# Query buffer zeroed by ScalarE and VectorE instead of by transfers, loads in order of use, one stack copy, and ScalarE rounding the values

## The chip, the core and the metric

The kernel runs on one core of a Trainium2 chip. The metric is the device time of one execution in microseconds (us), inputs and outputs in HBM. The engines named below are TensorE (PE), VectorE (DVE), ScalarE (ACT), GpSimd (POOL) and SyncE (SP), which here only issues transfers. Before the change: 224.24 us, median of 3 runs (221.9 to 224.44).

## What is computed

A transformer block with cross-attention and a mixture of experts, on 32 sequences of 64 tokens with 128 channels (2048 tokens):

```
x = x + xattn(layernorm(x), ctx, ctx)        # 16 heads of 8 channels, rotary q and k
x = x + ffn(layernorm(x))

xattn: q, k, v = x@Wq.T, ctx@Wk.T, ctx@Wv.T;  q, k rotated;  softmax(q k^T / sqrt(8)) v;  @Wo.T
ffn:   p = softmax(x@gate_w.T)               # 16 experts in 4 groups
       s = p + gate_b; the 2 groups with the largest sum of two best s; in them the 2 best s
       y = sum over the 2 experts of p_e * ((silu(x@We1_e + be1_e) * (x@We3_e + be3_e)) @ We2_e + be2_e)
       z = (silu(x@ws1 + bs1) * (x@ws3 + bs3)) @ ws2 + bs2
       return y + z
```

All experts are computed for all tokens; the two kept weights gate them.

## The kernel before

Tokens are cut into T = 16 tiles of 128 (two sequences each), in G = 4 groups of TG = 4 tiles. Accuracy near fp32 is had by splitting operands in a high part and a low part (the rest) and adding three products: `Vh`/`Vl` for the values, `ex` for q and k, `x2h`/`x2l`, `Gh`/`Gl`, `wh`/`wl`.

Every engine runs the same loop over steps `s`. The table LAG says for each operation how many steps behind tile 0 it runs, so that tile i has it at step i + LAG; the order inside a step is the order of the calls in the loop. One tile's way through the front:

- step i: `project` (PE, L999), four products of q, k, v into one of PB = 4 PSUM banks;
- i+1: `rotate` (DVE, L763), `hi_values` and `lo_values` (DVE, L783 and L791, round the values to fp16 and take the rest), `add_rotated` (POOL, L481);
- i+2: `hi_parts` (ACT, L590, two casts of q and k); i+3: `lo_parts` (POOL, L488, two subtractions);
- i+4: `turn_stacks` (PE, eight transposes); i+5: `store_stacks` (ACT, L577, one copy of the query stack into `stq`, one of the key stack into `stk`);
- i+14: `maxima` (PE, L1030) and `find_max` (DVE, L799, two reductions); after the fourth tile of a group `turn_m`, `negate_m`;
- i+21: `scores` (PE, L1056), `exps` and `hi_probs` (ACT); i+24: `lo_probs` (POOL, L524).

`weights` (ACT and POOL) splits the three expert weights at i = 0, 3, 6 and the router's at 9. Once a group, `norm_stats` (DVE) and `deviations` (POOL) make the reciprocal standard deviations that `rotate` needs.

`QM` holds the queries of a group spread over four row blocks (HQ = 4 heads), zero elsewhere; it has QR = 3 slots. SP's queue fills it: `load_qm(g)` copies four row blocks out of `stq`, `move_m(g)` puts in the negated maxima. Its zeros come from transfers: ScalarE clears `stk[:, 2:4]` (L569), and six transfers of 128x4096 fp16 copy that into `QM` (L423); the loads of groups 2 and 3 stand between them, and all of `load_qm` behind them. ScalarE also clears all of `Vh` and `Vl`.

Behind the attention there are 36 units (4 chunks of 512 tokens, each the shared expert and 8 pairs of experts), unit u at steps u + 41 (`up`, `silu`, `gated`) to u + 45. `up` makes two products into a pair of banks; the second waits for `gated` of the unit two before. The weights are routed in three rounds (ROUTE: groups 0; 1; 2 and 3). Each round has six parts, `route` 0 to 5, on VectorE between the other work; each part is a chain of small instructions.

## Time and profile before

| | |
|---|---|
| median of 3 runs | 224.24 us (221.9 to 224.44) |
| the profiled execution | 224.49 us |
| its span | 222.6 us |
| busy: PE, DVE, ACT, POOL | 176.3, 159.6, 139.8, 137.0 us |
| moved by DMA | 24.32 MB |

The span is what the hardware profiler saw between the first and the last instruction; a share of busy time is an average over stretches with different limits, so the waits are read stretch by stretch. "[idle before <-releaser]" is how long the engine stood still before an instruction and what ended it. An instruction on ScalarE or VectorE may start before the one ahead of it has ended, so a price in a row of work is read from start to start. PEclk is the granted TensorE clock as a share of 2.4 GHz.

### The profile page before, as it was taken

What the parts mean: (1) busy time and instruction counts of PE and PEld (TensorE: products, weight loads), DVE (VectorE), ACT (ScalarE), POOL (GpSimd) and SP (SyncE); (2) the same over time, 40 slices, a digit from 0 to 9 for tenths busy, and PEclk for the clock granted to TensorE, in tenths of its full rate; (3) what the DMA queues carried; (4) which work ended last, traced back from release to release, by engine and by line L of the source; (5) the groups of instructions that cost most, each with busy time, mean ns of one, the idle gap of its engine ahead of it and who ended that gap; (6) DMA issues with size and microseconds to landing.
All of it is one profiled execution on the core that took longest, in us unless ns stands there. A gap on an engine that the chain in (4) does not pass through costs nothing.

```text
span 222.6 us, 4647 instructions
## 1 busy us (share of the span) xinstructions
PE 176.3 (79%) x1538; PEld 138.9 (62%) x1538; DVE 159.6 (72%) x453; ACT 139.8 (63%) x276; POOL 137.0 (62%) x167
## 2 busy tenths in 40 slices
PE   1397885687797977786769799946899999999972
PEld 0396775576466755564658568824667868886850
DVE  4089996596698997559887986999666376556741
ACT  8516895595798999989136644932535664655531
POOL 0648999957199999999833254423445645646460
PEclk9999999796999999999556999999699999999997
DMA  5999999806014000000000533121221273155401
GB/s 146 316 381 417 417 412 187 136 6 94 0 31 76 4 0 7 0 3 0 4 0 6 147 92 123 24 85 63 94 97 47 75 213 120 28 147 182 144 1 47
DMA packets 29958, 24.32 MB, mean 109 GB/s; under 512 B 18976, under 2 KB 23600, under 8 KB 29168
## 3 DMA queue, kind: packets, MB, share of 16 engines
q1 hardware_dynamic: 29936, 24.05, 36.4%
q8 instruction: 12, 0.20, 0.4%
q14 instruction: 10, 0.08, 0.1%
HBM read 14.40 MB, written 1.18 MB: 70 GB/s over the span
## 4 chain that ended last, share of the span: by engine, by line
PE 36%; DVE 23%; POOL 15%; SPq 9%; DMA 8%; issue 5%; ACT 3%; POOLq 1%; DVEq 0%
PE ps L1147 9%; PE ps L1149 8%; PE ps L1148 8%; POOL shared L529 8%; SPq L404 5%; DMA xs<-in_x 3%; DMA QM<-stq 3%; DVE mx L807 2%; DVE ps L937 2%; PE ps L1193 2%; DVE G L944 2%; POOL rstd L536 2%; DVE yt L825 2%; PE ps L1043 2%; DMA QM<-mneg 1%
## 5 line engine op out<-in xcount | busy, mean ns | idle before, releaser
L547 POOL TENSOR_TENSOR Gl<-G,Gh 128x512 fp32r<-128x512 f32 x36 | 46.6, 1293 | 48.8 <-ACT Gh L692 25.8
L683 ACT ACTIVATE sil<-ps,pb 128x512 f32<-128x512 f32 x36 | 24.8, 689 | 24.9 <-PE ps L1149 24.6
L529 POOL TENSOR_TENSOR shared<-shared 128x1024 f16<-128x1024 f32 x16 | 34.1, 2134 | 6.7 <-ACT shared L641 6.4
L937 DVE SCALAR_TENSOR_TENSOR ps<-ps,pb,sil 128x512 f32<-128x512 f32 x32 | 24.2, 757 | 18.7 <-POOL Gl L547 9.3
L692 ACT CAST Gh<-G 128x512 fp32r<-128x512 f32 x36 | 22.1, 615 | 14.6 <-DVE G L944 12.5
L807 DVE TENSOR_REDUCE mx<-ps 128x8 f32<-128x512 f32 x32 | 20.8, 688 | 6.9 <-PE ps L1043 6.7
L944 DVE TENSOR_TENSOR G<-ps,W 128x512 f32<-128x512 f32 x32 | 22.1, 692 | 4.0 <-DMA W<-c_rows 3.0
L633 ACT ACTIVATE shared<-ps 128x512 f32<-128x512 f32 x32 | 17.8, 597 | 3.8 <-POOL shared L529 1.7
L1147 PE MATMUL ps<-x2h,w3h 128*128 128x512 f32 x36 | 14.7, 410 | 6.3 <-DVE G L944 5.4
L1043 PE MATMUL ps<-stk,QM 128*128 128x64 f16 x256 | 13.2, 200 | 4.9 <-DMA QM<-stq 3.5
L641 ACT CAST shared<-shared 128x1024 f16<-128x1024 f32 x16 | 16.7, 1045 | 0.5
L602 ACT CAST ex<-rs 128x256 f16<-128x256 f32 x32 | 11.6, 419 | 8.0 <-POOL rs L486 8.0
L1011 PE MATMUL ps<-pa,cT 128*128 128x256 f32 x32 | 12.2, 470 | 5.2 <-DMA xT<-in_xT 5.2
L1147 PE MATMUL ps<-x2h,w1h 128*128 128x512 f32 x36 | 16.1, 448 | 0.0
L1026 PE MATMUL ps<-ident,ex 128*128 128x128 f16 x128 | 10.8, 233 | 6.3 <-POOL ex L497 6.3
L1043 PEld LDWEIGHTS ps<-stk,QM 128*128 128x128 f16 x256 | 10.1, 102 | 9.3 <-DMA QM<-stq 3.9
L1147 PE MATMUL ps<-Gh,w2h 128*128 128x512 f32 x36 | 14.6, 406 | 1.4 <-POOL Gl L547 1.4
L825 DVE TENSOR_TENSOR yt<-ps,rsum 64x64 f32<-64x64 f32 x64 | 14.2, 223 | 2.0
L486 POOL TENSOR_TENSOR rs<-rt 128x256 f32<-128x256 f32 x16 | 11.6, 728 | 5.4 <-DVE rt L780 4.6
L1148 PE MATMUL ps<-x2l,w1h 128*128 128x512 f32 x36 | 14.6, 406 | 0.0
L587 ACT COPY stq<-ps 128x512 f16<-128x512 f16 x16 | 9.4, 590 | 8.0 <-DMA QM<-stq 4.6
L1149 PE MATMUL ps<-Gh,w2l 128*128 128x512 f32 x36 | 14.4, 400 | 0.0
(132 smaller groups left out, 526.6 us busy)
## 6 DMA issues: line engine op xcount, KB each, us to landing
W<-c_rows SPq DMA_DIRECT2D x64, 128.0 KB, 2.9
QM<-stk SPq DMA_DIRECT2D x6, 1024.0 KB, 10.5
QM<-stq SPq DMA_DIRECT2D x16, 128.0 KB, 3.8
shared<-in_w SPq DMA_DIRECT2D x3, 576.0 KB, 7.2
cT<-in_cT SPq DMA_DIRECT2D x4, 384.0 KB, 6.1
xs<-in_x SPq DMA_DIRECT2D x4, 256.0 KB, 7.2
xT<-in_xT SPq DMA_DIRECT2D x4, 256.0 KB, 6.5
out<-ob SPq DMA_DIRECT2D x4, 256.0 KB, 3.1
```

Source lines behind the costliest of these rows:

```text
L529: g_.tensor_tensor(Pl[:, i % 2], P32[:, i % 2], Ph[:, i % RP], ALU.subtract).then_inc(pl_ready, 1)
L547: g_.tensor_tensor(Gl[:, u % 2], G32[:, u % 2], Gh[:, u % 3].bitcast(F32), ALU.subtract) \
L683: a_.activation(sil[:, u % 2], bank(pair_of(u)[0]), ACT.Silu, bias=pb[:, B_B1 + j:B_B1 + j + 1]) \
L692: a_.copy(Gh[:, u % 3], G32[:, u % 2]).then_inc(gh_ready, 1)
L807: v_.tensor_reduce(dst, bank(6 + b).rearrange("p (s r k) -> p s r k", s=NS, r=2), X, ALU.max) \
L825: v_.tensor_tensor(dst[:, :, h2], o[rows, :, b, h2, 0:D], rr.unsqueeze(2).broadcast_to([S, NP, D]), ALU.mult) \
L937: v_.scalar_tensor_tensor(out=G32[:, u % 2] if j == JE else h3, in0=h3, scalar=pb[:, B_B3 + j:B_B3 + j + 1], in1=sil[:, u % 2], op0=ALU.ad ...
L944: v_.tensor_tensor(G32[:, u % 2], h3, W[:, v % WR], ALU.mult).then_inc(G_ready, 1)
L1043: last = t_.matmul(bank(6 + b)[:, S * n:S * n + S], two, stk[:, g, k, S * m:S * m + S], start=True, stop=True)
L1147: t_.matmul(o, wh[n][:, w], mh, start=start, stop=False)
L1148: t_.matmul(o, wh[n][:, w], ml, start=False, stop=False)
L1149: return t_.matmul(o, wl[n][:, w], mh, start=False, stop=stop)
```

## The change

Seven edits go together. (1) The six zeroing transfers go; ScalarE zeroes slots 0 and 2 of `QM` and VectorE slot 1, in ZP = 4 pieces each, of 128x1024 words. (2) Only the column of `Vh` and `Vl` that isn't overwritten is zeroed, by VectorE. (3) SP's loads are reordered: the first T0 = 2 tiles' inputs by themselves and early, the expert weights ahead of `pb`, the last two groups last. (4) `stq` and `stk` become one tensor `stacks`, stored by one copy per tile. (5) `hi_values` moves from VectorE at i+1 to ScalarE at i+2, behind the rotation; `lo_values` follows to i+2. (6) `norm_stats` and `deviations` come one step later, the splitting of weights three steps later. (7) In the last routing round, parts 2 and 3 come one step later, parts 4 and 5 two.

```diff
+ZP = 4
+T0 = 2
+PARTS = (0, T0, TG, 2 * TG, 3 * TG)
...
-    "weights_hi": 8, "hi_parts": 2, "hi_g": 42, "store_cT": 40,
+    "weights_hi": 11, "hi_parts": 2, "hi_g": 42, "store_cT": 40,
...
+    "late_route0": 0, "late_exp_logits": 0, "late_route1": 0, "late_route2": 1, "late_route3": 1,
+    "late_route4": 2, "late_route5": 2,
...
-        stk = sb("stk", [P, G, NS, TG * P], F16)
+        stacks = sb("stacks", [P, 2 + G, NS, TG * P], F16)
+        stq, stk = stacks[:, 0:2], stacks[:, 2:2 + G]
...
+            late = [0, 0, LAG["late_" + what]]
+            return [r for r, (g, n) in enumerate(ROUTE) if s - LAG[what] - late[r] == TG * (g + n) - 1]
...
             sp.dma_start(pa[:, A_Q:A_T], pack_a[:, A_Q:A_T]).then_inc(loaded_q, 16)
-            sp.dma_start(xs[:, 0:TG], x_v[0]).then_inc(loaded_x[0], 16)
             sp.dma_start(pa[:, 0:A_Q], pack_a[:, 0:A_Q]).then_inc(loaded_a, 16)
-            load_tiles(0)
+            load_tiles(0, T0)
+            load_x(0)
             sp.dma_start(pa[:, A_T:A_N], pack_a[:, A_T:A_N]).then_inc(loaded_t, 16)
-            load_tiles(1)
+            load_tiles(T0, TG - T0)
+            load_tiles(TG, TG)
             for g in range(1, G):
-                sp.dma_start(xs[:, g * TG:(g + 1) * TG], x_v[g]).then_inc(loaded_x[g], 16)
+                load_x(g)
+            load_weights(0)
+            load_weights(1)
+            load_weights(2)
             sp.dma_start(pb[:], pack_b).then_inc(loaded_b, 16)
...
+            load_tiles(2 * TG, TG)
+            load_tiles(3 * TG, TG)
...
-            sp.wait_ge(zeros_ready, 1)
-            half = NS * TG * BT // 2
-            for q in range(QR):
-                for h in range(2):
-                    sp.dma_start(QM[:, q, half * h:half * h + half].rearrange("p m h q -> p (m h q)"),
-                                 stk[:, 2:4].rearrange("p g s m -> p (g s m)")).then_inc(qm_zero[q], 16)
-                if CR + q < G:
-                    load_tiles(CR + q)
...
-            a_.memzero(stk[:, 2:4].rearrange("p g s m -> p (g s m)").bitcast(F32)).then_inc(zeros_ready, 1)
-            a_.memzero(Vh_all[:].bitcast(F32)).then_inc(vh_zero, 1)
-            a_.memzero(Vl_all[:].bitcast(F32)).then_inc(vl_zero, 1)
+            def zero_qm(z):
+
+                q, part = (0 if z < ZP else 2), z % ZP
+                n = NS * TG * BT // ZP
+                a_.memzero(QM[:, q, n * part:n * part + n].rearrange("p m h q -> p (m h q)").bitcast(F32)) \
+                  .then_inc(qm_zero_act, 1)
+
+            zero_qm(0)
+            zero_qm(1)
             act.wait_ge(centered, 1)
             a_.copy(wqc[:], bank(4)[:, 0:C]).then_inc(wqc_ready, 1)
+            for z in range(2, ZP + 2):
+                zero_qm(z)
...
-                a_.copy(stq[:, g % 2, :, c], src[:, 0])
-                a_.copy(stk[:, g, :, c], src[:, 1]).then_inc(stk_ready, 1)
+                both = stacks[:, g % 2:g + 3:g + 2 - g % 2, :, c]
+                a_.copy(both, src).then_inc(stk_ready, 1)
...
+            def hi_values(i):
+
+                act.wait_ge(rot_done, 2 * (i + 1))
+                if i == 0:
+                    act.wait_ge(vh_zero, 1 + BT)
+                src = bank(i % PB)[:, 2 * C:4 * C].rearrange("p (b h w) -> p b h w", b=BT, w=D)
+                a_.copy(Vh[:, i, :, :, 0:D], src).then_inc(vh_ready, 1)
...
+            v_.memset(Vh[:, :, :, :, D], 0.0).then_inc(vh_zero, 1)
+            v_.memset(Vl[:, :, :, :, D], 0.0).then_inc(vl_zero, 1)
...
+            for z in range(ZP - 1):
+                zero_qm(z)
```

What follows are instructions in program order, each with its source line, its kind, output and input by the program's names, the output's shape, and the semaphores it waits for. On VectorE at the head, before (`BN_STATS` and `BN_AGGR` are `norm_stats`, the four rows on `rt` one `rotate`):

```order
L758 BN_STATS stat<-xs 128x6 [waits loaded_x1]
L758 BN_STATS stat<-xs 128x6 x3
L761 BN_AGGR mv<-stat 128x2 [waits stats] x4
L776 TENSOR_TENSOR rt<-ps,pa 128x128 [waits rstds,loaded_t,qkv_done]
L777 TENSOR_TENSOR rt<-ps,pa 128x128
L778 SCALAR_TENSOR_TENSOR rt<-ps,rstd,pa 128x128
L780 SCALAR_TENSOR_TENSOR rt<-ps,rstd,pa 128x128
L789 CAST Vh<-ps 128x32x8 [waits vh_zero,qkv_done]
L797 TENSOR_TENSOR Vl<-ps,Vh 128x32x8 [waits vl_zero,vh_ready]
```

And of the change, at the same place:

```order
L821 TENSOR_TENSOR rt<-ps,pa 128x128 [waits rstds,loaded_t,qkv_done]
L822 TENSOR_TENSOR rt<-ps,pa 128x128
L823 SCALAR_TENSOR_TENSOR rt<-ps,rstd,pa 128x128
L825 SCALAR_TENSOR_TENSOR rt<-ps,rstd,pa 128x128
L803 BN_STATS stat<-xs 128x6 [waits loaded_x1]
L803 BN_STATS stat<-xs 128x6 x3
L806 BN_AGGR mv<-stat 128x2 [waits stats] x4
L821 TENSOR_TENSOR rt<-ps,pa 128x128 [waits qkv_done]
```

The statistics of group 1 have moved behind the first rotation, and the cast into `Vh` is gone from VectorE.

ScalarE in the front of the change, from the last zeroed piece to the first stack copy (before, each tile had two copies of 128x4x128, into `stq` and `stk`, then the two casts into `ex`):

```order
L590 ACTIVATE QM<-QM 128x1024
L624 CAST ex<-rs 128x16x16 [waits rs_ready]
L624 CAST ex<-rs 128x16x16
L633 CAST Vh<-ps 128x32x8 [waits rot_done]
L610 COPY stacks<-ps 128x2x4x128 [waits stackT_done]
L624 CAST ex<-rs 128x16x16 [waits stackT_done,rs_ready]
```

One copy of both stacks stands where two stood, and the cast of the values has joined each tile's work.

VectorE in the last routing round, before, from the end of part 3 (`ps<-ps,pb,sil` and `G<-ps,W` are `gated` of a unit, `G<-ps,pb,sil` that of a shared unit; rows on `gt`, `tt`, `cc` are the routing):

```order
L905 TENSOR_TENSOR gt<-gt,gs 128x128 [waits routed]
L937 SCALAR_TENSOR_TENSOR ps<-ps,pb,sil 128x512 [waits sil_ready,gl_ready,H3_done,routed]
L944 TENSOR_TENSOR G<-ps,W 128x512 [waits spread_done1,U_ready]
L912 TENSOR_REDUCE tt<-gt 128x8
L913 TENSOR_TENSOR gt<-gt,tt 128x128 [waits routed]
L914 TENSOR_TENSOR gt<-gt,pb 128x128 [waits routed]
L915 TENSOR_REDUCE tt<-gt 128x8 [waits routed]
L916 TENSOR_TENSOR gt<-gt,tt 128x128 [waits routed]
L920 SCALAR_TENSOR_TENSOR gt<-gt 128x128 [waits routed]
L937 SCALAR_TENSOR_TENSOR G<-ps,pb,sil 128x512 [waits sil_ready,gl_ready,H3_done,routed]
```

And of the change, from the same place:

```order
L943 TENSOR_TENSOR gt<-gt,gs 128x128 [waits routed]
L975 SCALAR_TENSOR_TENSOR G<-ps,pb,sil 128x512 [waits sil_ready,gl_ready,H3_done,routed]
L975 SCALAR_TENSOR_TENSOR ps<-ps,pb,sil 128x512 [waits gl_ready,sil_ready,H3_done]
L982 TENSOR_TENSOR G<-ps,W 128x512 [waits spread_done2,U_ready]
L950 TENSOR_REDUCE tt<-gt 128x8
```

Parts 2 and 3 have let one more unit's `gated` pass, parts 4 and 5 two.

## Rows read from the trace of the kernel before

**Rows 1.** Chain of waits in order of time: start us, us, what.

```profile
37.86 3.51 DMA QM<-stq
...
57.47 0.41 PE ps L1070 x4
```

**Rows 2.** Timeline of the head: start us, us, engine, line, operation [idle before].

```profile
1.11 1.34 DVE L749 MEMSET ex<- 128x1536 f32 x1 [1.11 <-PEq L1283]
...
2.01 1.91 ACT L569 ACTIVATE stk<-stk 128x2048 uint32<-128x2048 uint32 x1
...
11.94 0.87 DVE L758 BATCH_NORM_STATS2 stat<-xs 128x6 f32<-128x128 f32 x4 [6.66 <-DMA xs<-in_x]
```

**Rows 3.** Groups, 8 to 57 us: busy us, mean ns of one | idle before.

```profile
L486 POOL TENSOR_TENSOR rs<-rt 128x256 f32<-128x256 f32 x16 | 11.6, 728 | 5.4 <-DVE rt L780 4.6
L602 ACT CAST ex<-rs 128x256 f16<-128x256 f32 x32 | 11.6, 419 | 8.0 <-POOL rs L486 8.0
...
L497 POOL TENSOR_TENSOR ex<-rs,ex 128x128 f16<-128x128 f32 x16 | 6.9, 429 | 0.0
...
L789 DVE CAST Vh<-ps 128x256 f16<-128x256 f32 x16 | 6.7, 416 | 0.0
...
L778 DVE SCALAR_TENSOR_TENSOR rt<-ps,rstd,pa 128x128 f32<-128x128 f32 x16 | 5.5, 341 | 0.0
...
L479 POOL TENSOR_TENSOR rstd<-mv,mhalf 128x4 f32<-128x4 f32 x3 | 3.1, 1043 | 0.3
L503 POOL TENSOR_TENSOR w1l<-shared,w1h 128x1152 fp32r<-128x1152 f32 x1 | 2.6, 2635 | 0.0
```

**Rows 4.** Timeline of ScalarE in the front.

```profile
26.78 1.17 ACT L608 CAST w1h<-shared 128x1152 fp32r<-128x1152 f32 x1
...
28.45 0.59 ACT L587 COPY stq<-ps 128x512 f16<-128x512 f16 x1
...
29.40 0.74 ACT L602 CAST ex<-rs 128x256 f16<-128x256 f32 x2
30.02 0.61 ACT L587 COPY stq<-ps 128x512 f16<-128x512 f16 x1
```

**Rows 5.** Timeline at the end of the front.

```profile
50.49 1.28 DVE L807 TENSOR_REDUCE mx<-ps 128x8 f32<-128x512 f32 x2
...
57.92 1.27 ACT L633 ACTIVATE shared<-ps 128x512 f32<-128x512 f32 x2 [0.83 <-PE ps L1070]
```

**Rows 6.** Timeline of GpSimd in the middle, two tiles running.

```profile
100.33 2.13 POOL L529 TENSOR_TENSOR shared<-shared 128x1024 f16<-128x1024 f32 x1
...
103.75 2.13 POOL L529 TENSOR_TENSOR shared<-shared 128x1024 f16<-128x1024 f32 x1
```

**Rows 7.** Windows: from:to, us; busy by engine (instructions); PEclk, DMA share, GB/s.

```profile
145.00:150.00 5.00, 1.68 (x8) 1.08 (x7) 4.66 (x12) 1.47 (x4) 1.09 (x2) 1.00 0.25 81
150.00:155.00 5.00, 3.84 (x16) 2.48 (x14) 4.62 (x11) 1.52 (x3) 2.39 (x2) 1.00 0.25 84
155.00:160.00 5.00, 3.30 (x10) 2.63 (x11) 4.14 (x7) 1.86 (x4) 2.48 (x2) 0.79 0.23 77
160.00:165.00 5.00, 5.00 (x17) 3.19 (x17) 1.96 (x4) 2.75 (x5) 1.35 (x2) 0.87 0.34 120
```

**Rows 8.** Timeline of VectorE in the last routing round.

```profile
143.72 0.26 DVE L886 TENSOR_TENSOR sums<-gt 128x96 f32<-128x96 f32 x1
...
147.59 0.76 DVE L937 SCALAR_TENSOR_TENSOR ps<-ps,pb,sil 128x512 f32<-128x512 f32 x1
...
151.60 0.75 DVE L937 SCALAR_TENSOR_TENSOR G<-ps,pb,sil 128x512 f32<-128x512 f32 x1
...
155.17 0.75 DVE L937 SCALAR_TENSOR_TENSOR ps<-ps,pb,sil 128x512 f32<-128x512 f32 x1
```

**Rows 9.** Timeline of TensorE, first product of two units running.

```profile
138.30 0.40 PE L1147 MATMUL ps<-x2h,w1h 128*128 128x512 f32 x1
...
140.37 0.40 PE L1147 MATMUL ps<-x2h,w1h 128*128 128x512 f32 x1
```

More of the change, by code:

```diff
@@ L196, in program @@
         wqc_ready = sem("wqc_ready")
-        loaded_xT = [sem(f"loaded_xT{g}") for g in range(G)]
+        loaded_xT = [sem(f"loaded_xT{n}") for n in range(len(PARTS))]
         c_kept = [sem(f"c_kept{n}") for n in range(NC)]
@@ L201, in program @@
         loaded_x = [sem(f"loaded_x{g}") for g in range(G)]
-        loaded_c = [sem(f"loaded_c{g}") for g in range(G)]
+        loaded_c = [sem(f"loaded_c{n}") for n in range(len(PARTS))]
         loaded_w = [sem(f"loaded_w{n}") for n in range(3)]
@@ L206, in program @@
         stored = [sem(f"stored{n}") for n in range(2)]
-        zeros_ready = sem("zeros_ready")
-        qm_zero = [sem(f"qm_zero{q}") for q in range(QR)]
+        qm_zero_act = sem("qm_zero_act")
+        qm_zero_dve = sem("qm_zero_dve")
         ex_zero = sem("ex_zero")
@@ L307, in round_at @@
         def round_at(s, what):
-            return [r for i in met(s, what, T) for r, (g, n) in enumerate(ROUTE) if i == TG * (g + n) - 1]
+            late = [0, 0, LAG["late_" + what]]
+            return [r for r, (g, n) in enumerate(ROUTE) if s - LAG[what] - late[r] == TG * (g + n) - 1]
         def experts_at(s, what):
@@ L397, in load_qm @@
                 if g < QR:
-                    sp.wait_ge(qm_zero[g], 16 * 2)
+                    if g == 1:
+                        sp.wait_ge(qm_zero_dve, ZP)
+                    else:
+                        sp.wait_ge(qm_zero_act, ZP if g == 0 else 2 * ZP)
                 else:
@@ L503, in weight_lo @@
                 g_.tensor_tensor(wl[n][:], wraw[n], wh[n][:].bitcast(F32), ALU.subtract).then_inc(wl_ready, 1)
-            deviations(0)
             for b in range(BT):
@@ L513, in _ @@
             pool.wait_ge(vh_zero, 1 + BT)
+            deviations(0)
             def weights(i):
@@ L579, in store_stacks @@
                 act.wait_ge(stackT_done, i + 1)
-                if i == 2 * TG:
-                    for q in range(QR):
-                        act.wait_ge(qm_zero[q], 16 * 2)
                 g, c = i // TG, slice(P * (i % TG), P * (i % TG) + P)
@@ L740, in _ @@
                     hi_parts(i)
+                for i in tile_at(s, "hi_values"):
+                    hi_values(i)
                 for u in unit_at(s, "hi_g"):
@@ L744, in _ @@
                     store_cT(n)
+                for z in met(s, "zero_qm_act", ZP - 2):
+                    zero_qm(ZP + 2 + z)
         @block.vector
@@ L752, in _, with zero_qm @@
             v_.memset(keys[:, :, 1, :, MROW], 1.0).then_inc(ex_zero, 1)
+            def zero_qm(z):
+                n = NS * TG * BT // ZP
+                v_.memset(QM[:, 1, n * z:n * z + n].rearrange("p m h q -> p (m h q)").bitcast(F32), 0.0) \
+                  .then_inc(qm_zero_dve, 1)
+            for z in range(ZP - 1):
+                zero_qm(z)
             def norm_stats(g):
@@ L781, in rotate @@
                                         in1=pairs(sin), op0=ALU.mult, op1=ALU.mult).then_inc(rot_done, 1)
-            def hi_values(i):
-                dve.wait_ge(qkv_done, i + 1)
-                if i == 0:
-                    dve.wait_ge(vh_zero, 1 + BT)
-                src = bank(i % PB)[:, 2 * C:4 * C].rearrange("p (b h w) -> p b h w", b=BT, w=D)
-                v_.tensor_copy(Vh[:, i, :, :, 0:D], src).then_inc(vh_ready, 1)
             def lo_values(i):
@@ L967, in _ @@
                     route(r, 4)
-                for i in tile_at(s, "hi_values"):
-                    hi_values(i)
                 for g in next_group_at(s, "nstats"):
@@ L991, in _ @@
                     route(r, 5)
+                for z in met(s, "zero_qm_dve", 1):
+                    zero_qm(ZP - 1)
         @block.tensor
@@ L1002, in project @@
                     pe.wait_ge(loaded_a, 16)
[L1003 to L1005 removed]
+                if i in PARTS:
+                    pe.wait_ge(loaded_c[PARTS.index(i)], 16)
+                    pe.wait_ge(loaded_xT[PARTS.index(i)], 16)
                 if i >= PB:
```

27 lines of the change are left out of this document (14 added, 13 removed).

## Prediction

> **What bounds the kernel now.** I read the chain of waits in order of time first, then the timeline at its joints. The kernel has three stretches. In the front (to about 58 us) sixteen tiles are projected, rotated and stacked; in the middle the probabilities are made; behind it come the gated units. The reader is to see in the chain that the front ends at two transfers: the first copy of the query stacks into QM, which starts at 37.86 and takes 3.51, and the moved maxima, behind which the first scores start at 57.47 [rows 1]. The first copy stands on its queue behind six zeroing transfers of 1 MB each (128 partitions of 8 KB); I hold these for the cause of its lateness. The maxima wait for VectorE's last two halves of the first four tiles, which end at 51.77 [rows 5], 5.7 us before the scores. The middle is GpSimd's alone: one tile every 3.42 us [rows 6], so what the front gains arrives there as a plain shift. The last stretch is TensorE's, except for 145 to 165: TensorE is busy 1.68, 3.84 and 3.30 of 5 us in three windows, and the granted clock is 0.79 and 0.87 in the last two [rows 7]. There VectorE has the third routing round, packed between few gated units [rows 8].
>
> **The front, part by part.** *Zeroing.* The six transfers and their 6 MB go. ScalarE zeroes 8 pieces of 1024 words, VectorE 4. ScalarE took 1.91 us for 2048 words [rows 2], so a piece is taken at 1.0 (0.96 by halves, at most 1.91). VectorE's 1536 words took 1.34, so a piece is 0.9. ScalarE loses the three old clears; its first six pieces are done near 9, under the input loads; the last two, behind tiles 0 and 1, stand where it waits for rotated tiles. VectorE's head is that 1.34, three pieces 2.7, and two columns of the value buffers (bounded by nothing and 0.5 each, as a third of the 1536 words), done near 6.5, before rows of x can be there. Cost nothing; without the cover it would be 1 to 2 us.
>
> *Head.* The first two tiles' inputs are split off, so projection can start once 0.6 MB has moved instead of 1.2. But the statistics of group 1, at 11.94 before [rows 2], now stand ahead of rotation 1 instead of rotation 0, and 2.2 MB still go ahead of their load: with two more issues I take 12.1. Rotation 0 needs x, its statistics 1.3 and GpSimd's deviations 1.3; with x landing anywhere from 6 to 9 that is over before 12.1. Rotation 1 starts at 13.4, GpSimd's deviations of group 1 are done at 14.8, the sum of tile 1 at 15.6. So the head brings little; its order only moves 1.3 us of GpSimd's work forward.
>
> *Pace.* GpSimd per tile: one sum 0.73 and two low parts of 0.43, overlapping a little: 1.64 [rows 3]. VectorE without the cast: rotation 0.9 (a multiply pair and a fused pair of 0.34, overlapping) and low values 0.4, of as many elements as the cast (0.416). ScalarE: from start to start the two stack copies take 0.95 and the two casts 0.62 [rows 4]. One copy of both halves I take at 0.95 too (at least 0.8; at most two full ones, 1.18). The cast of the values was 0.416 on VectorE; ScalarE's casts of as many elements have a mean of 0.419, 0.31 each in a row [rows 3, 4]. I take 0.31 (at most 0.42). So ScalarE goes from 1.57 to 1.88 per tile, bounds 1.7 and 2.2, and becomes the slowest engine. The Trainium skill, in "ScalarE: Activation LUTs", section "Rules for kernel authors", wants cheap elementwise work on VectorE, up to three times faster at 16 bits, and so speaks against moving this cast. The trace does not agree: the two engines' means are the same, the source being fp32 in PSUM. By the rule the cast would be three times 0.416, and the sum would be the slow rival's.
>
> *The chain.* From 15.6 the rotations 2 and 3 (VectorE has low values and its last piece between) and GpSimd's sums give low parts of tile 1 at 19.7, of tile 2 at 21.3; deviations 1.3 [rows 3]; tile 3 at 24.3. ScalarE copies its stack from 25.1. From there ScalarE is the bound: seven steps of 1.88 and two casts of weights among them (1.17 each [rows 4], 1.06 to the next start): 40.3, when the high values of tile 12 are ready. VectorE, which could have gone on near 38.7, then does: low values 0.4, twice (rotation 0.9, two maxima 1.28 [rows 5], low values 0.4), two maxima: 47.1. With 5.7 us from the maxima to the scores as before: 52.8. The weights' low parts (2.6 each [rows 3]) stand three steps later; the last two end, with the router's, at 52.9, and the first exponential needs them too. The first copy of QM has landed by 31 and holds nobody; that of group 2 is issued by 46.4, before the maxima move. So the scores' first exponential comes 4.6 us earlier than 57.92 [rows 5], at 53.3: **4.6 us**.
>
> Bounds: at 2.2 per tile ScalarE is 2.3 later, gain 2.3; at 38.7 on VectorE it is 6.2.
>
> **The third routing round.** Parts 2 and 3 (143.72 to 147.59) come one step later, parts 4 and 5 (2.5 and 2.9) two steps [rows 8]. Nothing is added; VectorE stays as busy, but it reaches gated units earlier. In times of before: unit 8 from 143.7 to 145.1 (it started at 147.59), parts 2 and 3 to 149.0, unit 9 to 149.7, unit 10 to 151.2, part 4 to 153.7, unit 11 to 155.2, part 5 to 158.1, unit 12 to 159.6. TensorE needs 2.07 us per unit when nothing is waited for (138.30 to 140.37, [rows 9]), and each unit's second product waits for the gate of two units before. Walking this through, it waits 2.05, 1.3 and 1.25 us: 4.6 together. The first three windows of [rows 7] show 6.2 idle. Gain 1.6. The slow clock cost 0.21 and 0.13 of 5 us, 1.7 us of full speed; as no single wait is as long as the 3.3 us in the first window, I take it as regained: **3.3 us** together. Bounds: 1.0 (waits hardly shorter, clock falls as before) and 4.2 (waits on GpSimd and ScalarE behind the stall go too, 0.9).
>
> **Sum.** The profiled execution took 224.5 us, of which 222.6 is span; the median is 224.24, so they stand for each other. 224.5 - 4.6 - 3.3 = **216.6**.
>
> **Rivals.**
> - *ScalarE eats the front's gain.* For it: from 1.57 to 1.88 per tile, and VectorE's low values now wait for it and TensorE's bank for them. Against: GpSimd's pace was the bound before. Front gain 0 to 2.3, say 1.2: 220.0.
> - *The routing round brings nothing.* The waits move to other units and the clock falls elsewhere. For it: VectorE's work in the stretch is the same. Against: TensorE has units to work on in between. 219.9.
> - *ScalarE as the bound, slower than before.* Place: steps 8 to 17 of the front. If copy and cast cost 0.88 us per tile more than I take (nine steps, 7.9 us), all is lost; slower by 2% needs 1.35 more. The rule above gives 0.94 more: 225.1. The nearest rows' upper ends speak for 0.34 more.
> - *More than forecast.* Both upper bounds: 224.5 - 6.2 - 4.2 = 214.1, and 213 if the head gains a us.
>
> **How the numbers follow.** Forecast 0.61; ScalarE eats the gain 0.14; routing brings nothing 0.12; slower 0.04; more 0.09. A difference under 2% cannot be told from no change here: 219.8 and 228.7 are the marks. Faster is the forecast, the last rival, and a part of the first two (0.06): 0.76. Same 0.20, slower 0.04. The range goes from 213.0 to 221.0: below from the last rival, above past the first two.
>
> **What would show it.** Right: no transfers from stk into QM; the first maxima near 36 with no wait for a transfer; ScalarE without gaps from 25 to 47; the first exponential near 53; 3.42 us per tile behind it; TensorE idle under 5 us in the routing stretch, clock near 1. Wrong: a merged copy above 1.2 or a value cast above 0.45; the first scores later than 55.5; a TensorE wait over 3 us, or a clock of a half, in the gated units.

## The result, and the profile after

The changed kernel takes 221.41 us, the median of 17 runs (219.31 to 223.64), beside 224.24 for 17 of the kernel before (221.9 to 227.72). The ratio is 0.9877, 95% interval 0.984 to 0.9915: 2.8 us less, where 7.9 were forecast, and outside the range. Times of one kernel scatter by 4 to 6 us from one execution to the next; this matters below. The ratios leave out executions that ran markedly longer and the medians don't, so a ratio is not just the quotient of two medians. The profiled execution took 221.58 us, its span is 219.8; the transfers moved 18.04 MB.

The head, timeline of the changed kernel (VectorE, GpSimd):

```profile
2.61 0.48 DVE L783 MEMSET Vh<- 128x512 f16 x1 [2.61 <-issue]
4.88 0.48 DVE L784 MEMSET Vl<- 128x512 f16 x1 [1.79 <-issue]
5.61 1.34 DVE L785 MEMSET ex<- 128x1536 f32 x1 [0.24 <-issue]
...
10.40 0.81 DVE L803 BATCH_NORM_STATS2 stat<-xs 128x6 f32<-128x128 f32 x4
...
15.18 0.26 DVE L821 TENSOR_TENSOR rt<-ps,pa 128x128 f32<-128x128 f32 x1
...
14.29 0.72 POOL L503 TENSOR_TENSOR rs<-rt 128x256 f32<-128x256 f32 x1 [1.22 <-DVE rt L825]
```

The two small column memsets take until 5.4: the first starts at 2.61, where VectorE started at 1.11 before, and 1.8 us stand empty ahead of the second. The pieces of the buffer follow, and the statistics, which before started at 4.12, start at 10.40. Rotation 1 comes at 15.18 (forecast 13.4).

TensorE has a price here that the forecast did not have. With its inputs earlier, it has projected the first four tiles by 12.33. The next needs a PSUM bank, and the first one is free only when VectorE has made tile 0's low values out of it, at 16.49. So TensorE stands still for 4.31 us, and then it runs at half clock: the granted clock is 0.50 from 18 to 24 us. Timeline of TensorE, first in the changed kernel, then in the kernel before, where the clock of these 6 us is 1.00 in this trace (the rows L1064 and L1026 are the transposes of tiles 0 and 1):

```profile
16.64 0.69 PE L1049 MATMUL ps<-pa,cT 128*128 128x256 f32 x2 [4.31 <-DVE Vl L834]
...
20.05 1.04 PE L1064 MATMUL ps<-ident,ex 128*128 128x128 f16 x8 [1.45 <-POOL ex L514]
...
23.12 1.03 PE L1064 MATMUL ps<-ident,ex 128*128 128x128 f16 x8
```

```profile
19.01 0.62 PE L1026 MATMUL ps<-ident,ex 128*128 128x128 f16 x8 [1.63 <-POOL ex L497]
...
20.73 0.62 PE L1026 MATMUL ps<-ident,ex 128*128 128x128 f16 x8
```

From one tile's transposes to the next it is 3.07 us instead of 1.72 (3.06 or 3.07 in every trace with the changed front, 1.72 to 3.06 in four with the old one). The low parts of tile 1 had been ready since 21.63. The rest of the front, same view, one wait of each kind (ScalarE, TensorE, VectorE, GpSimd):

```profile
42.52 0.38 ACT L633 CAST Vh<-ps 128x256 f16<-128x256 f32 x1
42.79 1.02 ACT L610 COPY stacks<-ps 128x1024 f16<-128x1024 f16 x1
...
35.47 0.62 PE L1064 MATMUL ps<-ident,ex 128*128 128x128 f16 x8 [1.02 <-POOL ex L514]
...
36.32 0.43 DVE L834 TENSOR_TENSOR Vl<-ps,Vh 128x256 f16<-128x256 f32 x1 [1.51 <-ACT Vh L633]
...
27.53 0.73 POOL L503 TENSOR_TENSOR rs<-rt 128x256 f32<-128x256 f32 x1 [1.47 <-DVE rt L825]
...
55.70 0.41 PE L1108 MATMUL ps<-QM,stacks 128*64 128x256 f16 x4 [0.57 <-DMA QM<-mneg]
...
56.15 1.28 ACT L663 ACTIVATE shared<-ps 128x512 f32<-128x512 f32 x2 [0.47 <-PE ps L1108]
```

The answers to [rows 1, 5]: first scores at 55.70, first exponential at 56.15, so the front gains 1.8 us, not 4.6. The first maxima come 1.7 earlier, and no transfer of the query stacks is waited for there any more (TensorE, the kernel before and the changed one):

```profile
41.42 0.72 PE L1043 MATMUL ps<-stk,QM 128*128 128x64 f16 x16 [2.21 <-DMA QM<-stq]
```

```profile
39.75 0.63 PE L1081 MATMUL ps<-stacks,QM 128*128 128x64 f16 x16
```

In this pair of traces the gain then goes. The rests of the probabilities (`lo_probs`), timeline of GpSimd, first in the changed kernel, then in the kernel before:

```profile
58.58 2.12 POOL L546 TENSOR_TENSOR shared<-shared 128x1024 f16<-128x1024 f32 x1 [2.60 <-ACT shared L671]
61.68 4.23 POOL L546 TENSOR_TENSOR shared<-shared 128x1024 f16<-128x1024 f32 x2 [0.97 <-ACT shared L671]
66.15 4.35 POOL L546 TENSOR_TENSOR shared<-shared 128x1024 f16<-128x1024 f32 x2 [0.24 <-ACT shared L671]
72.70 2.13 POOL L546 TENSOR_TENSOR shared<-shared 128x1024 f16<-128x1024 f32 x1 [0.97 <-ACT shared L671]
76.43 2.14 POOL L546 TENSOR_TENSOR shared<-shared 128x1024 f16<-128x1024 f32 x1 [0.26 <-ACT shared L671]
```

```profile
60.35 2.13 POOL L529 TENSOR_TENSOR shared<-shared 128x1024 f16<-128x1024 f32 x1 [5.88 <-ACT shared L641]
62.79 4.23 POOL L529 TENSOR_TENSOR shared<-shared 128x1024 f16<-128x1024 f32 x2 [0.31 <-ACT shared L641]
67.26 4.36 POOL L529 TENSOR_TENSOR shared<-shared 128x1024 f16<-128x1024 f32 x2 [0.24 <-ACT shared L641]
72.97 2.13 POOL L529 TENSOR_TENSOR shared<-shared 128x1024 f16<-128x1024 f32 x1
76.41 2.13 POOL L529 TENSOR_TENSOR shared<-shared 128x1024 f16<-128x1024 f32 x1
```

The lead is 1.77, 1.11, 1.11, 0.27 and 0 us. It goes in two steps, at least in these two executions. At 58.6 to 61.7 the clock is down (windows, columns as in [rows 7]); at 70 TensorE waits for group 3's query copy:

```profile
58.00:60.00 2.00, 2.00 (x21) 1.02 (x22) 0.57 (x1) 1.34 (x4) 1.42 (x1) 0.53 0.01 2
```

```profile
70.16 0.41 PE L1081 MATMUL ps<-stacks,QM 128*128 128x64 f16 x8 [1.50 <-DMA QM<-stacks]
```

The routing stretch, windows, answering [rows 7], and the last chunk's end on ScalarE (217.61 before):

```profile
145.00:150.00 5.00, 3.15 (x13) 1.98 (x11) 4.69 (x13) 1.81 (x4) 2.21 (x2) 1.00 0.27 92
150.00:155.00 5.00, 4.74 (x14) 3.83 (x15) 4.76 (x10) 2.51 (x4) 2.57 (x2) 0.66 0.37 127
155.00:160.00 5.00, 4.84 (x17) 2.50 (x15) 4.66 (x11) 1.79 (x3) 1.28 (x1) 1.00 0.17 52
160.00:165.00 5.00, 4.38 (x21) 3.61 (x22) 4.17 (x7) 3.14 (x5) 2.63 (x3) 1.00 0.28 71
```

```profile
214.78 0.69 ACT L739 ACTIVATE yo<-ps,pb 128x512 f32<-128x512 f32 x1 [2.40 <-PE ps L1187]
```

TensorE is idle for 2.9 us of 20 (forecast 4.6). That is not yet a gain, since the clock falls once all the same, to 0.66, and busy time at a lower clock is longer for the same work. From these two traces alone one would say: the routing brought 2.8 us, the front nothing (**theory A**). The rivals: the front brought it all (**B**), or each a part (**C**).

### The profile page after: what moved, and what is told of

Same layout as the page of the kernel before. It is cut to its first block, busy times and chain, and to the rows that moved or that the text cites. A ratio compares the mean times of both kernels' runs of the same rounds, so it can differ in the third digit from the quotient of the medians.

```text
span 219.8 us, 4639 instructions
## 1 busy us (share of the span) xinstructions
PE 181.8 (83%) x1538; PEld 142.5 (65%) x1538; DVE 158.8 (72%) x443; ACT 144.6 (66%) x281; POOL 137.0 (62%) x167
## 2 busy tenths in 40 slices
DMA packets 29383, 18.04 MB, mean 82 GB/s; under 512 B 18912, under 2 KB 24048, under 8 KB 29360
## 4 chain that ended last, share of the span: by engine, by line
PE 36%; POOL 21%; DVE 19%; issue 10%; DMA 5%; ACT 5%; SPq 2%; POOLq 1%; DVEq 0%; ACTq 0%
PE ps L1185 9%; PE ps L1186 8%; PE ps L1187 8%; POOL shared L546 7%; POOL rs L503 4%; POOL ex L514 2%; PE ps L1108 2%; POOL ex L512 2%; PE ps L1081 2%; DMA QM<-stacks 2%; DVE ps L975 2%; DVE yt L863 2%; DVE G L982 2%; POOL rstd L496 2%; POOL rstd L553 2%
## 5 line engine op out<-in xcount | busy, mean ns | idle before, releaser
L722 ACT CAST Gh<-G 128x512 fp32r<-128x512 f32 x36 | 22.1, 615 | 13.8 <-DVE G L982 10.4
L610 ACT COPY stacks<-ps 128x1024 f16<-128x1024 f16 x16 | 16.3, 1018 | 4.5 <-PE ps L1064 4.4
L1185 PE MATMUL ps<-x2h,w3h 128*128 128x512 f32 x36 | 15.3, 424 | 3.1 <-DVE G L975 2.1
L624 ACT CAST ex<-rs 128x256 f16<-128x256 f32 x32 | 11.5, 412 | 8.0 <-POOL rs L503 8.0
L1064 PE MATMUL ps<-ident,ex 128*128 128x128 f16 x128 | 11.6, 243 | 5.7 <-POOL ex L514 5.6
L1081 PE MATMUL ps<-stacks,QM 128*128 128x64 f16 x256 | 13.9, 205 | 2.7 <-DMA QM<-stacks 1.5
L1081 PEld LDWEIGHTS ps<-stacks,QM 128*128 128x128 f16 x256 | 10.7, 106 | 7.8 <-issue 4.8
L1187 PE MATMUL ps<-x2h,w3l 128*128 128x512 f32 x36 | 14.6, 405 | 0.0
L1186 PE MATMUL ps<-x2l,w3h 128*128 128x512 f32 x36 | 14.5, 404 | 0.0
```

The costliest lines, as they stand in the source:

```text
L722: a_.copy(Gh[:, u % 3], G32[:, u % 2]).then_inc(gh_ready, 1)
L1081: last = t_.matmul(bank(6 + b)[:, S * n:S * n + S], two, stk[:, g, k, S * m:S * m + S], start=True, stop=True)
L1185: t_.matmul(o, wh[n][:, w], mh, start=start, stop=False)
L1186: t_.matmul(o, wh[n][:, w], ml, start=False, stop=False)
L1187: return t_.matmul(o, wl[n][:, w], mh, start=False, stop=stop)
```

## Experiments: one part of the change alone

**Routing alone.** The kernel before with edit 7:

```diff
+            late = [0, 0, LAG["late_" + what]]
+            return [r for r, (g, n) in enumerate(ROUTE) if s - LAG[what] - late[r] == TG * (g + n) - 1]
```

> The kernel before with one part of the change alone: the third routing round's parts 2 and 3 one step later and its parts 4 and 5 two steps later. Theory A (the whole gain of the changed kernel, 2.8 us, is the routing's, and the earlier first exponential is given back between 58 and 76 us): about 221.4 us, 2.9 below the kernel before, first exponential still near 57.9. Rival B (the routing moves nothing and the 2.8 us are the front's): 224 us, within 0.5 of the kernel before. Rival C (each brings a half): about 222.8.

Measured: 223.26 us (12 runs), ratio 0.9947, interval 0.9892 to 1.0003: 1.2 us less, 2.4 at most.

**Front alone.** The changed kernel with edit 7 undone:

```diff
-    "late_route0": 0, "late_exp_logits": 0, "late_route1": 0, "late_route2": 1, "late_route3": 1,
-    "late_route4": 2, "late_route5": 2,
+    "late_route0": 0, "late_exp_logits": 0, "late_route1": 0, "late_route2": 0, "late_route3": 0,
+    "late_route4": 0, "late_route5": 0,
```

> The changed kernel with the routing table's six delays at 0: the front's changes alone (zeroing by ScalarE and VectorE, order of loads, one stack copy, values rounded by ScalarE). Theory A: first exponential 1.8 us earlier than before (near 56.1), but the score pass meets the old times again by 77 us and the end is within 0.5 us of the kernel before, about 224. Rival B: 221.5. Rival C: about 222.8.

Measured: 223.52 us (12 runs), ratio 0.9939, interval 0.9893 to 0.9985: 1.4 us less. Theory A asked for 0.9877 and 1.0, B for 1.0 and 0.9877. Both times of A and the second of B lie just outside the intervals, and 1.0 for the routing alone (B) just inside, so these times speak for C, and the two parts make up the whole, but by themselves they settle it barely; the traces below do more. What misled me was to read two single executions as the kernels.

**Both kernels once more**, unchanged, for a second trace of each.

> The kernel before once more, for a second trace of it: how much of the difference between the two traces is the kernels' and how much one execution's clock. If the granted clock of a stretch is one execution's, the first exponential comes again at 57.9, the maxima of 12 to 107 us again take 27.4, but the length from the last rest of the probabilities (107.2) to the last chunk (217.6), 110.4 us in the first trace, comes shorter, near 109, and the gap between the first and second rest of the probabilities (2.44) may be 3.4.

> The changed kernel once more, for a second trace. First exponential again at 56.15 within 0.1. If the half clock at 58 to 61 us belongs to this execution alone, the second rest of the probabilities starts 0.5 earlier than 61.68; if it follows from what stands ahead of it in this kernel, 61.7 again. The length from the last rest of the probabilities to the last chunk again 107.6.

The times were 224.03 and 220.61. With these traces the span can be cut in three at GpSimd's rests of the probabilities and ScalarE's last `yo`, all read from the timelines:

| kernel | first rest | first to last rest | last rest to last `yo` |
|---|---|---|---|
| before, two traces | 60.35, 60.75 | 46.87, 47.32 | 110.39, 108.86 |
| changed, two traces | 58.58, 58.95 | 48.62, 47.46 | 107.58, 107.39 |
| front alone | 58.72 | 47.39 | 108.99 |
| routing alone | 60.39 | 48.50 | 109.17 |

The routing's edit acts only in the last of the three columns, so for the first two there are three traces with the old front and three with the new one. Their means: the first rest comes 1.75 us earlier (60.50 and 58.75) and the last one 1.5 (108.06 and 106.57). So the front brings about 1.75 and pays about 0.3 back; the pair of the first traces alone said that all was paid back. In the last column the routing is worth 1.4 us by these traces. The 110.39 of the first one, on which the prediction was built, was 1.5 us longer than the same kernel's next. The clock at 58 us was one execution's too: the second trace of the changed kernel has it full, the second rest follows the first by 2.44 instead of 3.10; and with the routing alone, behind the old front, it is 0.50 from 54 to 62 us. Second trace of the changed kernel (windows, then timeline of GpSimd):

```profile
58.00:60.00 2.00, 1.72 (x28) 1.10 (x29) 0.86 (x3) 1.92 (x4) 1.05 (x1) 1.00 0.00 0
```

```profile
61.39 4.22 POOL L546 TENSOR_TENSOR shared<-shared 128x1024 f16<-128x1024 f32 x2 [0.31 <-ACT shared L671]
```

## Experiments: what takes the front's gain back

**A fourth slot of `QM`.** Group 3's copy waits for the scores of tile 3, since it reuses slot 0. Here it gets a slot of its own, in the memory that the inputs and rotated tiles leave free, zeroed by VectorE and GpSimd:

```diff
+            fourth = front[:, 0:4096].bitcast(F16).rearrange("p (m h q) -> p m h q", h=HQ, q=S)
...
-                    for hb in range(2):
-                        sp.wait_ge(ST_done[hb], TG * (g - QR + 1))
+                    sp.wait_ge(fourth_zero, 3)
...
+                    v_.memset(front[:, 1024 * z:1024 * z + 1024], 0.0).then_inc(fourth_zero, 1)
...
+                    g_.memset(front[:, 2048:4096], 0.0).then_inc(fourth_zero, 1)
```

> The changed kernel with a query buffer of four slots instead of three: the fourth lies where the front's inputs and rotated tiles were, is zeroed by VectorE (two pieces of 1024 columns) and GpSimd (2048 columns) once these are free, and group 3's copy no longer waits for the scores of tile 3. Theory A (this copy gives back about 0.8 of the front's 1.8 us): its transfers end before 69 us, TensorE's wait of 1.5 us at 68.7 goes, and the kernel ends 0.8 to 1.5 us earlier than the changed one, near 220.3. Rival E (GpSimd's 3.42 us per tile bound the pass from 61 us on whatever the copy does, or the half clock takes it): no change, within 0.3. It becomes slower if the memsets delay the maxima or the first rest of the probabilities.

> The kernel with the fourth slot once more, beside the two runs of this call that change it: 219.9 within 0.5 again, first exponential 56.18, last rest of the probabilities 105.9, last chunk 213.3 in its trace, if the small scatter of its first six times was no chance.

Measured: 219.88 us (6 runs, ratio 0.9837, 0.9796 to 0.9878), and again 220.95 (6 runs, 0.9879, 0.9794 to 0.9964). The small scatter of the first six was chance. The median of all twelve is 220.0, 1.4 below the changed kernel; but by the ratios (mean 0.9858 beside 0.9877) it is 0.4 us, with an interval of over 1 us to either side. The whole times don't resolve what the slot is worth; the traces do. The first trace, SyncE and then GpSimd:

```profile
61.24 4.04 SPq L434 DMA_DIRECT2D front<-stacks  x4
```

```profile
66.17 4.36 POOL L551 TENSOR_TENSOR shared<-shared 128x1024 f16<-128x1024 f32 x2 [0.24 <-ACT shared L681]
71.72 2.14 POOL L551 TENSOR_TENSOR shared<-shared 128x1024 f16<-128x1024 f32 x1
75.15 2.13 POOL L551 TENSOR_TENSOR shared<-shared 128x1024 f16<-128x1024 f32 x1
```

Up to 66.17 it stands as the changed kernel within 0.04, half clock included; then the tile that came at 72.70 comes at 71.72 and the next at 75.15 instead of 76.43. From tile 3's rest to tile 6's GpSimd takes, in us:

| front | without the slot, three traces | with the slot |
|---|---|---|
| before | 9.15, 9.63, 9.86 | 8.97 |
| changed | 10.28, 9.74, 9.71 | 8.98, 8.98 |

Four more kernels with the slot, further down, show 8.98 to 8.99; in the other two the rows don't part there. So the copy costs 0.7 to 1.3 us behind the changed front and 0.2 to 0.9 behind the old one: it was in the way before the change, and 0.35 us more by the means after it.

**The two parts of the change on this base.** The fourth slot without edit 7, and the kernel before with edit 7 and the fourth slot (both edits as above):

> The kernel with the fourth slot, whose times scatter least (219.4 to 220.2), without the six delays of the third routing round: what the later routing is worth in this front. If it is worth the 2.9 us by which the last projection came earlier in the changed kernel's profile: 222.7. If the 1.1 us between the kernel before and the one with the routing alone are all of it: 221.0. If nothing: 219.9.

> The kernel before (query buffer zeroed by transfers, two stack copies, values on VectorE) with the routing's delays and the fourth slot: beside the changed kernel with the fourth slot (219.9) it prices the front's part of the change where group 3's copy is no longer late. If the front's 1.8 us at the first exponential reach the end: 221.6. If the front gives nothing whatever the copy does: 219.9.

Measured: 221.59 (12 runs, ratio 0.9917, 0.9881 to 0.9954) and 222.32 (12 runs, 0.9940, 0.9902 to 0.9977). Against the mean of the two ratios with everything, 0.9858, the routing is worth 0.6% or 1.3 us, and the front 0.8% or 1.8 us: all of what it is ahead at the first exponential. The intervals of such differences are about 1.3 us to either side, so that 1.8 here and 1.4 to 1.6 without the slot are not told apart. The slot behind the old front brought 0.1% (0.9940 and 0.9947), which is within the noise too, though the table shows its 0.2 to 0.9 us.

**Filled waits.** On the fourth slot, twelve matmuls that nobody reads, so that TensorE does not stand still ahead of the scores:

```diff
+                if s in (18, 20, 21):
+                    pe.wait_ge(vl_ready, 13 if s == 18 else T)
+                    for _ in range(4):
+                        t_.matmul(bank(0 if s == 18 else 3), ident16[:], stk[:, 0, 0],
+                                  start=True, stop=True)
```

> The kernel with the fourth slot and three times four matmuls of 512 columns whose result nobody reads, in TensorE's waits at about 51, 55 and 57 us. If the half clock at 58 to 61 us comes from the waits ahead of it, the granted clock of 56 to 62 is 1.0 instead of 0.72, the second rest of the probabilities starts near 61.2 instead of 61.7, and the end is 0 to 0.5 below 219.9. If the added work itself brings the half clock or stands in the way of the scores: first exponential and end up to 1 us later.

Measured: 221.47 us (6 runs), 0.9898 (0.9833 to 0.9964), beside 0.9879 without them: no faster. In its trace the windows from 58 to 62 have a clock of 1.00, but four fillers ran at half clock themselves and were in the way (timeline of TensorE):

```profile
52.63 1.91 PE L1295 MATMUL ps<-stacks,ident 128*128 128x512 f16 x4
```

The first rest came at 60.44 instead of 58.62, the last 46.65 later. The second trace of the fourth slot, with a clock of 1.00 there and no fillers, has the same 46.65, the first, with 0.55, has 47.30: the clock's part is 0.65 us in executions that have it (by the two traces of the changed kernel 48.62 and 47.46, so up to 1.2), and these fillers are no way to get it. Since an unfilled execution has the full clock too, this doesn't show that the fillers made it.

## Experiments: what holds the front

**Statistics first.** VectorE's column memsets and pieces behind `norm_stats(0)`:

```diff
-            v_.memset(Vh[:, :, :, :, D], 0.0).then_inc(vh_zero, 1)
-            v_.memset(Vl[:, :, :, :, D], 0.0).then_inc(vl_zero, 1)
...
-            for z in range(ZP - 1):
-                zero_qm(z)
...
             norm_stats(0)
+            v_.memset(Vh[:, :, :, :, D], 0.0).then_inc(vh_zero, 1)
+            v_.memset(Vl[:, :, :, :, D], 0.0).then_inc(vl_zero, 1)
+            for z in range(ZP - 2):
+                zero_qm(z)
```

> The changed kernel with VectorE's first statistics ahead of the column memsets and of its pieces of the query buffer (one more piece moved behind the first rotation). Theory A (the head is late because the statistics stood behind 8 us of memsets): statistics end near 4.9 instead of 11.5, the first sum near 12 instead of 14.29, TensorE's wait for tile 4 about 1.5 to 2 shorter, first exponential near 54.5 instead of 56.15; but the end stays within 0.7 of the changed kernel, since group 3's query copy still waits for the scores of tile 3. Rival D (the front's time goes straight to the end): 1.5 us faster than the changed kernel. If the empty 1.8 us ahead of each column memset belong to these instructions, they move with them.

Measured: 222.57 us, 0.9911 (0.9868 to 0.9954). A miss: the statistics came early, but GpSimd's deviations stand behind its own memsets, which wait for VectorE's column, so the first sum was at 15.20 instead of 14.29, rotation 1 at 16.10 instead of 15.18, and the first exponential at 57.23. It does show that the empty time belongs to the column memsets, timeline of VectorE:

```profile
9.40 0.48 DVE L843 MEMSET Vh<- 128x512 f16 x1 [1.80 <-issue]
11.66 0.48 DVE L844 MEMSET Vl<- 128x512 f16 x1 [1.77 <-issue]
```

**Columns off VectorE.** GpSimd writes all of `Vh`'s column (four memsets of 64x256), ScalarE clears `Vl` in one piece; with and without the fourth slot:

```diff
+                for own in range(BT):
+                    pool.wait_ge(*((vh_zero, BT * b + own) if b + own else (consts, 1)))
+                    g_.memset(Vh[S * own:S * own + S, :, b, :, D], 1.0 if own == b else 0.0) \
+                      .then_inc(vh_zero, 1)
...
+            a_.memzero(Vl_all[:].bitcast(F32)).then_inc(vl_zero, 1)
```

> The changed kernel with nothing ahead of the first statistics: GpSimd writes the whole value column of Vh (four memsets of 64x256 in its empty first 6 us), ScalarE clears Vl in one contiguous piece in its empty time from 8.2 us, and VectorE's pieces of the query buffer come one at a time, the first behind the statistics, the others behind the first rotations. Theory A (the head is late by VectorE's column memsets, 2.27 us each with the empty time ahead of them): statistics end near 7.6, first sum near 10 to 11 instead of 14.29, TensorE's wait for tile 4 below 2 us, first exponential 1.5 to 3 us before 56.15. The end, with group 3's query copy still behind the scores of tile 3: 0.5 to 1.5 below the changed kernel. Rival: ScalarE's 1.79 us per tile and its pieces of the buffer, not the start, set the first exponential: then it moves by under 1 us.

> Both: the early statistics of the run beside it and the fourth slot of the query buffer. If the front's gain reaches the end once nothing behind it is late, this is 1.5 to 3 us below the kernel with the fourth slot alone (219.9), near 217.5. If the pass over the tiles is held by something else between 58 and 76 us, it stays within 0.5 of 219.9.

Measured: 222.03 (6 runs, 0.9889, 0.9808 to 0.9969) and 219.94 (6 runs, 0.9835, 0.9783 to 0.9888). With the slot, timelines of VectorE and GpSimd:

```profile
7.36 0.87 DVE L808 BATCH_NORM_STATS2 stat<-xs 128x6 f32<-128x128 f32 x4 [4.57 <-DMA xs<-in_x]
...
13.09 0.87 DVE L808 BATCH_NORM_STATS2 stat<-xs 128x6 f32<-128x128 f32 x4 [1.88 <-DMA xs<-in_x]
...
11.29 0.72 POOL L508 TENSOR_TENSOR front<-front 128x256 f32<-128x256 f32 x1 [1.22 <-DVE front L830]
```

The first sum is 3 us earlier (11.29 for 14.29), but group 1's rows of x land at 13.1 and its statistics stand ahead of rotation 1, so the second is only 1.0 earlier, the last 0.6, and the first exponential comes at 55.76 instead of 56.18 and 56.68 in the slot's two traces. Without the slot it came at 56.65. The rival's "under 1 us" held.

**ScalarE's load** up and down, on the fourth slot: the values back on VectorE (`hi_values` and `lo_values` at lag 1), and two stack copies again:

```diff
-                a_.copy(both, src).then_inc(stk_ready, 1)
+                a_.copy(stq[:, g % 2, :, c], src[:, 0])
+                a_.copy(stk[:, g, :, c], src[:, 1]).then_inc(stk_ready, 1)
```

> The kernel with the fourth slot and the high values back on VectorE, as in the kernel before. If ScalarE's pace sets the front (its period of 1.79 us per tile holds 0.27 for these values, over 13 tiles 3.5 us at most), the last sum comes 1 to 3 us before 46.9 and the end 1 to 2 us below 219.9. If VectorE, which has 0.42 more per tile then, is as late: last sum and end within 0.5 of the kernel with the fourth slot. If VectorE becomes the bound: up to 1.5 us slower.

> The kernel with the fourth slot and the stacks copied in two halves again (0.61 each in the kernel before) instead of one copy of 1024 columns (1.02). What the merging is worth: ScalarE's period grows by 0.2 per tile, over 13 tiles up to 2.6 us at the first exponential; if ScalarE's pace sets the front, last sum 1.5 to 2.6 later than 46.9 and the end 1.5 to 2.5 above 219.9; if not, within 0.5.

Measured: 220.59 (12 runs, 0.9879, 0.9836 to 0.9922), first exponential at 55.92; and 219.84 (6 runs, 0.9848, 0.9807 to 0.9889), first exponential at 57.16. Times of 6 to 12 runs don't tell these two from the slot's 220.0, and first exponentials of one kernel differ by 0.4 to 0.5 between two traces. The stretch in which ScalarE is the bound is much steadier. From the copy of tile 3's stacks to that of tile 10 it takes 15.04 and 15.02 us in the slot's two traces and 13.40 without the values: 1.6 us less. But VectorE, which has the cast now, is late at the head (tile 3's copy at 28.69 instead of 27.77 and 28.29), and another part goes behind tile 10. Two copies take 0.95 from start to start where one takes 0.90, so they cost little: 15.20.

The Trainium skill ("ScalarE: Activation LUTs", "Rules for kernel authors") wants simple arithmetic such as add and mul on VectorE, which it calls up to about 3 times faster in bf16. It does not name casts or fp32 sources there, and no run here shows such a factor: the cast on ScalarE was 0.38 beside 0.416 on VectorE [rows 3], and having it back on VectorE made the kernel no faster.

**GpSimd's load** down, on the fourth slot:

```diff
-                g_.tensor_tensor(wl[n][:], wraw[n], wh[n][:].bitcast(F32), ALU.subtract).then_inc(wl_ready, 1)
+                c = slice(0, 64)
+                g_.tensor_tensor(wl[n][:, c], wraw[n][:, c], wh[n][:, c].bitcast(F32), ALU.subtract) \
+                  .then_inc(wl_ready, 1)
...
-                return t_.matmul(o, wl[n][:, w], mh, start=False, stop=stop)
+                return t_.matmul(o, wh[n][:, w], mh, start=False, stop=stop)
```

This kernel leaves work out: GpSimd makes 64 of 1152 columns of each rest, and the products with the rests take the rounded weights at the same size, so its output is not the block's.

> The kernel with the fourth slot, with work left out: GpSimd subtracts 64 instead of 1152 columns for each of the three weights' rests (2.64 us each), and the products with the weights' rests use the rounded weights in their place, at the same size. It prices GpSimd in the front. If GpSimd holds the front (1.64 us per tile, 1.35 per group's deviations, 7.9 for the three rests: 33.5 busy of the 36.6 us from the third sum to the end of the last rest), last sum 1.5 to 2.5 before 46.9, first exponential 1 to 2 before 56.15, and the end 1 to 2 below 219.9. If ScalarE or the transfers of the row maxima hold it: first exponential within 0.4.

Measured: 219.25 us (4 runs, 0.9782, 0.9668 to 0.9897), too few to tell it from the slot's 0.9858. The first exponential stayed, timeline of ScalarE:

```profile
56.04 1.28 ACT L675 ACTIVATE shared<-ps 128x512 f32<-128x512 f32 x2 [1.90 <-PE ps L1124]
```

Taking 7.5 us off GpSimd moves it by 0.1. But the cut in stretches, from the timelines, shows more than this one number (in us; starts of rotation 1, of the copy of tile 3's stacks, of the cast of tile 12's values, and the first exponential):

| kernel | rotation 1 | copy 3 | values 12 | first exponential |
|---|---|---|---|---|
| changed, two traces | 15.18, 15.19 | 27.75, 28.24 | 42.52, 43.00 | 56.15, 56.52 |
| fourth slot, two traces | 15.18, 15.18 | 27.77, 28.29 | 42.55, 43.05 | 56.18, 56.68 |
| statistics first | 16.10 | 28.69 | 43.45 | 57.23 |
| columns off VectorE | 14.36 | 27.77 | 42.52 | 56.65 |
| the same, with the slot | 14.16 | 27.20 | 41.93 | 55.76 |
| short weight rests | 15.19 | 28.49 | 43.24 | 56.04 |

From copy 3 to values 12 it is 14.73 to 14.77 us in every row. There ScalarE has no gap above 0.1 us, and taking the values off it shortened that stretch; so ScalarE holds the front from tile 3 to tile 12, whatever the others do. Ahead of it the engines wait for each other in turn, TensorE at half clock among them, and the head's lateness goes through: rotation 1 0.9 later gives a first exponential 0.7 to 1.1 later, and 1.0 earlier, on the fourth slot, 0.4 to 0.9 earlier. Behind it, from values 12 on, it is 13.5 to 13.8 us in four of these kernels and 14.1 in the fifth (columns off VectorE without the slot, where an earlier head therefore brought nothing). With the short rests it is 12.80: by this one trace GpSimd's load costs 0.8 there, hidden by a late tile 3. No run here has two reliefs at once. The removal of the zeroing transfers and the order of the loads were never undone by themselves, so how the front's 1.75 us divide among its edits is not shown.

## Why the prediction failed, step by step

Of the 5.1 us that are missing, 2.85 went in the front, about 0.3 in the middle and about 2 in the routing.

- **Zeroing "done near 6.5, cost nothing": wrong, and with the next point the step that matters most.** Pieces were priced right (0.91 on VectorE, about 1.0 on ScalarE), but the columns, "bounded by nothing and 0.5 each", took about 2 and 2.27, and I put a third memset of 1.34 and three pieces ahead of the statistics without asking who waits. These ended at 11.5; with nothing ahead of them they end at 7.5 to 8.5 in three runs. Rotation 1 came at 15.18 instead of 13.4. Group 1's rows of x, too, land later than the 12.1 that I took: at 13.1 and 13.3 in the two runs in which VectorE waits for them.
- **TensorE's wait and clock: not in the forecast.** The low parts of tile 3 ended at 26.06 instead of 24.3, which is rotation 1's 1.8. ScalarE copied its stacks at 27.75 instead of 25.1: another 0.9. TensorE runs at half clock just ahead, its transposes of tile 1 come 1.5 after the low parts that they need, and ScalarE, which waits for them, has no gap from that tile's copy on (24.18). In the second trace the clock is low beyond 24 us too (0.67 from 24 to 26), and the copy comes at 28.24. That the 0.9 is the clock's is argued from these rows; no run undid it.
- **Pace: price and mechanism right.** The merged copy 1.02 (0.91 from start to start), the cast 0.38 (0.27): ScalarE's period 1.79, beside the 1.88 I took. "From there ScalarE is the bound" gave 15.2 us from tile 3's copy to the end of tile 12's values, and 15.15 were measured (27.75 to 42.9 instead of 25.1 to 40.3). The maxima ended at 49.4 instead of 47.1.
- **"5.7 us from the maxima to the scores as before": 6.3.** The negation stood behind a cast of weights and of values on ScalarE until 50.42. The first exponential: 56.15 instead of 53.3. The front's term was 1.8 us, below its lower bound of 2.3.
- **"Arrives there as a plain shift": nearly.** By three traces with each front, 1.5 of 1.75 us are left at the last rest. The middle is not GpSimd's alone: group 3's copy cannot start before the scores of tile 3 and then takes 6 us (issued at 63.91, landed at 70.1), which costs 0.35 us more behind the changed front. In the kernel before TensorE waited for it too (1.29 us ahead of 70.43).
- **Routing: the waits right, the clock wrong.** Forecast were 4.6 us of idle time on TensorE. In the five traces with the later routing whose four windows from 145 to 165 all have the full clock it is 4.4, as in the second one of the changed kernel:

```profile
145.00:150.00 5.00, 2.86 (x12) 2.08 (x12) 4.72 (x12) 1.73 (x4) 1.42 (x2) 1.00 0.40 112
150.00:155.00 5.00, 3.91 (x17) 2.81 (x15) 4.72 (x10) 1.96 (x4) 2.60 (x2) 1.00 0.36 108
155.00:160.00 5.00, 3.80 (x12) 2.02 (x13) 4.69 (x11) 2.00 (x4) 1.28 (x1) 1.00 0.16 56
160.00:165.00 5.00, 5.00 (x25) 4.08 (x25) 4.13 (x7) 3.21 (x6) 3.44 (x3) 1.00 0.32 116
```

  But the 1.7 us of clock that I counted as regained brought nothing. One such fall (the losses, each window's length times what its clock lacks to 1, add up to 1.7 us) is in six more traces with the later routing, and their last stretch is 107.3 to 107.7 us as it is in the five; only the two in which the losses are 2.8 and 3.3 have 109.1 to 109.2. The term was 1.2 to 1.4 instead of 3.3, about the 1.6 of the waits. It was also taken from one execution whose last stretch was 1.5 us longer than the next one's.
- **Rivals.** "ScalarE eats the front's gain" gave the nearest number, 220.0, for the wrong reason: the front did keep under 2.3, but ScalarE's load was the forecast one, and the loss lay ahead of it. "The routing brings nothing" has three comparisons against it (1.2, 1.4 and 1.3 us), each near the edge of its interval, and so have the lengths of the last stretch: 107.3 to 107.7 us in eleven traces with it and 109.1 to 109.2 in two, 108.9 to 110.4 in the four without.

## What to carry over

When a summed chain comes out late, compare it with the trace at its joints before blaming the model: here the stretch with the slowest engine was forecast to 0.1 us and only began 2.65 us late, by a few memsets priced at nothing and, as far as the rows show, by a wait of another engine that was left out. Let nothing stand ahead of the first instruction of a chain unless its price is known from a row of its own kind. A gain ahead of a stretch with a fixed pace shrinks if something inside has a time of its own, buffers that are reused above all. And take a term for waits or clock from at least two traces: between two executions of one kernel a stretch differed here by 1.5 us, and two single traces said that the front's gain was all lost, where six say that most of it was kept.
